# Marking the picked experts by the match's own mark, and their product on GpSimd, in a state-space scan fused with a mixture of experts

## The chip, the cores and the metric

One Trainium2 chip, one of its cores. The metric is the device time of one execution in microseconds, from the slowest (here the only) core; for each kernel the median of several executions is given. In the rows, PE is TensorE (PEld its weight loads), DVE is VectorE, ACT is ScalarE, POOL is GpSimd, SP is SyncE, which here only issues DMAs; SPq, ACTq and so on are the engines' instruction queues.

## The reference

The input x has 2 sequences of 2048 tokens with 128 features. It is normalised, and two branches that read the normalised rows are added to it:

```python
x = x + attn(xn) + ffn(xn)          # xn = layernorm(x)
# attn: a selective scan with 16 states for each of 128 features
h = dAt * h + dBt * xt[..., None]
y = einsum('bdn,bn->bd', h, Ct) + Dp * xt
# ffn: 64 experts, 8 of them for each token, and a shared expert
scores = sigmoid(xf @ router_w.T);  sfc = scores + correction_bias
# the 4 of 8 groups with the largest sum of their two best sfc stay; masked = 0 elsewhere
_, tidx = top_k(masked, 8)
tw = take_along_axis(scores, tidx);  tw = tw / (tw.sum(-1) + 1e-20) * 2.5
acc = acc + c[:, None] * (relu2(xf @ wu) @ wd)      # over the experts, c from tw
```

The change touches the routing: which 8 experts a token takes, and the sum of their scores by which the weights are divided.

## The kernel before

The 4096 tokens are worked in 8 chunks of 512. A chunk has 34 slots: 2 for the shared expert and 32 for pairs of experts. In each slot PE makes the up product U of one pair (lines 1038 to 1040, three matmuls), DVE takes its positive part times the gate (L885; L889 in the two shared slots, without a gate), ACT squares it (L715), and PE multiplies it down into DN three slots later (L1088). Two slots further the same engines carry one of the 16 states of the scan: ACT makes the decay (L685, L691), POOL multiplies the input by B into the row buffer (`inject`, L537), DVE scans (L944) and multiplies by C (L897), POOL adds that to `yacc` (L546), ACT squares the state (L707).

Everything that prepares the *next* chunk is laid into these slots by hand: each engine has a function `prep(pc, slot)` that is called after the slot's main work, and each engine runs its program in the order written. Where one engine needs another's result it waits on a semaphore, and all that is written behind the wait on that engine waits too. The part of this preparation around the change, for chunk pc inside chunk pc-1:

- slot 17.5 on DVE: `g1c` marks the groups kept, by comparing the group sums before and after the match (L852); POOL then masks the scores (slot 18, L461 and L464).
- slots 20.5 and 21 on DVE: `match_replace` writes -3e38 over each token's 8 largest masked scores (L863), and at 21.5 `picked` is found by comparing that with `masked`, entry by entry (L868).
- slot 22: DVE multiplies `picked` by `sig`, the scores, into `masked` (L872); POOL multiplies `picked` by `root` into `cc` (L477). `root` is the scores' square root: the gate enters before the square.
- slot 22.5 on DVE: the sum over the experts, `wsum` (L875).
- slot 23 on POOL, "the power" below: `wsum` scaled, to the power -1/2, and times `cc` (L483, L485, L487).
- slot 26: PE transposes `cc` (L1079), ACT copies it to `gate` (L669) and issues its DMA to DRAM (L672). The next chunk's gates are read back from there, each broadcast to 128 partitions.

SP issues the loads in one written order, and each waits for what it needs before all that stands behind it. Around a chunk's end: the gates of the old chunk's last pairs (`gates_in`, L359, which wait for DVE's L885 to have freed a buffer), x for the chunk after the next (L316), the row loads of the first two states of the new chunk (`rows`, L346, into one of 6 buffers), then the new chunk's first gates, which wait for the gate's DMA to have landed (`gate_stored`), and behind these the row load of the third state.

At the chunk's start POOL runs, in its order: inject of state 0 and of state 1 of the new chunk in the last slots of the old one, `ot` (L518), then inject of state 2 (slot 1), the power for the normalisation (L438) and the normalised x of the chunk after (`xn`, L444), which PE transposes in slot 4 (L1044).

Of the kernel before, what the change touches and what calls it, by code (L numbers as in the profile page):

```python
# [42 lines left out]
def layer_program(nc, x_in, wdt_in, bdt_in, wb_in, wc_in, alog_in, dp_in, rw_in, cbias_in,  # L43
# [47 lines left out]
    with ExitStack() as ctx:  # L91
# [126 lines left out]
        ym_done, yacc_done, carry_done, hsq_done, norm_done = (  # L218
            sem("ym_done"), sem("yacc_done"), sem("carry_done"), sem("hsq_done"), sem("norm_done"))
        zpos_ready, rest_begun = sem("zpos_ready"), sem("rest_begun")  # L220
        groups_ready, masked_ready, picked_ready = sem("groups_ready"), sem("masked_ready"), sem("picked_ready")
        dn_copied, rest_done, rest_kept, s_rest = sem("dn_copied"), sem("rest_done"), sem("rest_kept"), sem("s_rest")

        g_loaded = [sem(f"g_loaded{j}") for j in range(SBUFS)]
# [37 lines left out]

        B_POOL = [n for n in range(N)]
        LEAD = 2
        DVE_PREP = 11
        POOL_PREP = 6

        class Chain:
# [147 lines left out]
        def _(pool):  # L416
# [14 lines left out]
            def prep(pc, slot):  # L431
                chain = chains["p"]
                if slot == 1:
                    pool.wait_ge(var_ready, pc + 1)
                    alone(pool)
                    chain.then(g.tensor_scalar(vare[:, :], mv[:, :, 1], 1e-5, None, ALU.add))
                    chain.wait(True)
                    g.tensor_tensor(rstd[:, :], vare[:, :], halves[:, :], ALU.pow).then_inc(rstd_ready, 1)  # L438
                if slot == 2 and pc:
                    pool.wait_ge(rstd_ready, pc + 1)  # L440
                    wait(pool, lgt_done, pc)
                    alone(pool)
                    for k in range(KB):
                        i = g.tensor_scalar(xn[:, k, :], xs[:, k, :], mv[:, k, 0:1], rstd[:, k:k + 1],  # L444
                                            ALU.subtract, ALU.mult)
                    i.then_inc(xn_ready, 1)
                if slot == 5:
                    pool.wait_ge(xlo_ready, pc + 1)
                    pool.wait_ge(xhi_ready, pc + 1)
                    alone(pool)  # L450
                    chain.then(g.tensor_tensor(xt[:, :], x_hi[:, par(pc)].bitcast(F32),
                                               x_lo[:, par(pc)].bitcast(F32), ALU.add))

                if slot == 17:
                    pool.wait_ge(zpos_ready, pc + 1)
                    pool.wait_ge(log_done, pc + 1)
                    g.tensor_tensor(poly[:, :], poly[:, :], zpos[:, :], ALU.add).then_inc(sp_ready, 1)
                if slot == 18:
                    pool.wait_ge(groups_ready, pc + 1)
                    alone(pool)  # L460
                    chain.then(g.tensor_tensor(masked[:, :, :].rearrange("p k (g e) -> p (k g) e", g=G), sfc_g,  # L461
                                               g1c[:, :].unsqueeze(2).broadcast_to([P, KB * G, EG]), ALU.mult))
                    chain.wait(True)
                    g.tensor_scalar(masked[:, :, :], masked[:, :, :], 0.0, None, ALU.add).then_inc(masked_ready, 1)  # L464
                if slot == 19:
                    pool.wait_ge(rootq_ready, 2 * pc + 1)
                    pool.wait_ge(sig_one, pc + 1)
                    g.tensor_tensor(rootq[:, :, :], rootq[:, :, :], sig1[:, :, :], ALU.mult).then_inc(roots_done, 1)
                if slot == 21:
                    pool.wait_ge(rootq_ready, 2 * pc + 2)  # L470
                    g.tensor_tensor(root[:, :, :], root[:, :, :], rootq[:, :, :], ALU.mult).then_inc(roots_done, 1)
                if slot == 22:
                    pool.wait_ge(picked_ready, pc + 1)
                    pool.wait_ge(roots_done, 2 * pc + 2)
                    wait(pool, ct_done, pc)
                    alone(pool)
                    chain.then(g.tensor_tensor(cc[:, :, :].rearrange("p k (h s) -> p k s h", h=2),  # L477
                                               picked[:, :, :].rearrange("p k (s h) -> p k s h", h=2),
                                               root[:, :, :].rearrange("p k (s h) -> p k s h", h=2), ALU.mult))
                if slot == 23:  # L480
                    pool.wait_ge(wsum_ready, pc + 1)
                    alone(pool)
                    chain.then(g.tensor_scalar(wsum[:, :], wsum[:, :], 1e-20, 1 / 2.5, ALU.add, ALU.mult))  # L483
                    chain.wait(True)
                    chain.then(g.tensor_tensor(wroot[:, :], wsum[:, :], halves[:, :], ALU.pow))  # L485
                    chain.wait(True)
                    g.tensor_tensor(cc[:, :, :], cc[:, :, :], wroot[:, :].unsqueeze(2).broadcast_to([P, KB, E]),  # L487
                                    ALU.mult).then_inc(cc_ready, 1)
                if slot == 12:
                    pool.wait_ge(sig_ready, pc + 1)  # L490
                    alone(pool)
                    g.tensor_tensor(sfc[:, :, :], sig[:, :, :], cbias[:, :].unsqueeze(1).broadcast_to([P, KB, E]),  # L492
                                    ALU.add).then_inc(sfc_ready, 1)
                if slot == 25:
                    pool.wait_ge(dt_ready, pc + 1)
                    alone(pool)
                    g.tensor_tensor(dtx_all[:, sl(pc)], dt_all[:, sl(pc)], xt[:, :], ALU.mult).then_inc(dtx_ready, 1)
                if slot == 28:
                    if not isinstance(pc, int) or pc > 1:
                        pool.wait_ge(rest_kept, 16 * (pc - 1))  # L500
                        alone(pool)

                    g.tensor_tensor(rest[:, par(pc)], xt[:, :], dp[:, 0:1].broadcast_to([P, CT]),
                                    ALU.mult).then_inc(rest_begun, 1)
# [76 lines left out]
        def _(act_e):  # L581
# [22 lines left out]
            def prep(pc, slot):  # L604
# [56 lines left out]
                if slot == 24:  # L661
# [1 line left out]
                    alone(act_e)  # L663
                    a.activation(dt_all[:, sl(pc)], zt[:, :], ACT.Identity, scale=2.0 * DT_HALF,
                                 bias=dtmid[:, 0:1]).then_inc(dt_ready, 1)
                if slot == 26:
                    act_e.wait_ge(ct_done, pc + 1)
                    wait(act_e, gate_stored, 16 * pc)
                    a.activation(gate[:, :], M[0:E, :], ACT.Copy).then_inc(gate_ready, 1)  # L669
                    act_e.wait_ge(gate_ready, pc + 1)  # L670
                    alone(act_e)
                    act_e.dma_start(gate_rows_of(pc).rearrange("r e t -> e r t"),  # L672
                                    gate[:, :].unsqueeze(1).broadcast_to([E, GCOPIES, CT])).then_inc(gate_stored, 16)
# [95 lines left out]
        def _(dve):  # L769
# [24 lines left out]
            def prep(pc, slot):  # L794
# [48 lines left out]
                if slot == 17:  # L843
                    ch.wait(True)
                    for k in range(KB):
                        groups = slice(k * G, (k + 1) * G)
                        i = v.match_replace(out=g1b[:, groups], in_to_replace=gtop[:, k, :],
                                            in_values=g1a[:, groups], imm_value=-3.0e38)
                    ch.then(i)
                if slot == 17.5:  # L850
                    ch.wait()
                    v.tensor_tensor(g1c[:, :], g1a[:, :], g1b[:, :], ALU.not_equal).then_inc(groups_ready, 1)  # L852
                if slot in (19.5, 20):
                    if slot == 19.5:
                        dve.wait_ge(masked_ready, pc + 1)
# [4 lines left out]
                if slot in (20.5, 21):  # L860
                    ch.wait(True)
                    for k in range(KB // 2) if slot == 20.5 else range(KB // 2, KB):
                        i = v.match_replace(out=picked[:, k, :], in_to_replace=top8[:, k, :],  # L863
                                            in_values=masked[:, k, :], imm_value=-3.0e38)
                    ch.then(i)
                if slot == 21.5:
                    ch.wait()
                    v.tensor_tensor(picked[:, :, :], picked[:, :, :], masked[:, :, :],  # L868
                                    ALU.not_equal).then_inc(picked_ready, 1)
                if slot == 22:  # L870
                    dve.wait_ge(picked_ready, pc + 1)
                    ch.then(v.tensor_tensor(masked[:, :, :], picked[:, :, :], sig[:, :, :], ALU.mult))  # L872
                if slot == 22.5:
                    ch.wait()
                    v.tensor_reduce(wsum[:, :], masked[:, :, :], axis=AX.X, op=ALU.add).then_inc(wsum_ready, 1)  # L875

            def mul(c, slot):
# [156 lines left out]
        def _(pe):  # L1034
# [18 lines left out]
            def prep(pc, slot):  # L1053
# [15 lines left out]
                if slot == 10:  # L1069
                    pe.wait_ge(sig_exp, pc + 1)  # L1070
                    alone(pe)
                    three(M[:, :], proj_hi[:, 0, :], proj_lo[:, 0, :], par(pc)).then_inc(z_done, 1)
                if slot == 26:
                    pe.wait_ge(cc_ready, pc + 1)
                    pe.wait_ge(z_copied, pc + 1)
                    if pc > 1:
# [113 lines left out]
```

## Time and profile before

| | before |
|---|---|
| median of 3 runs | 571.87 us (571.67 to 572.81) |
| the profiled execution | 574.56 us, of which the span of its instructions is 572.8 us |
| PE busy | 508.6 us (89%) |
| DVE busy | 496.0 us (87%) |
| ACT busy | 470.4 us (82%) |
| POOL busy | 469.3 us (82%) |
| granted TensorE clock | 0.998 of full speed |

No engine is busy all the time and four of them are busy over 80%: the shares alone don't tell which one sets the time, and it changes within a chunk. What is waited for has to be read from the chain of waits and from the order of events in one chunk. The profiled execution is 0.5% above the median.

### The profile page before, as it was taken

To read this page: it belongs to the slowest core of one execution; us is meant where nothing else is said; L and a number is where in the kernel's file an instruction comes from. 1 tells how busy PE (TensorE), PEld (TensorE's weight loads), DVE (VectorE), ACT (ScalarE), POOL (GpSimd) and SP (SyncE) were. 2 spreads that over 40 slices of the span, in tenths; PEclk is the share of its full clock that TensorE was granted. 3 is DMA by queue.
4 is the path that set the end of the run, shared out by engine and by line. 5 is a ranking of instruction groups with operands and counts; after the bars stand their busy time and mean duration, and the time that the engine had idled before them with its cause. 6 is when DMAs were issued, how large, how long until landed. Compare 5 with 4: busy or idle time off the path is not lost.

```text
span 572.8 us, 7918 instructions
## 1 busy us (share of the span) xinstructions
PE 508.6 (89%) x1666; PEld 278.0 (49%) x1666; DVE 496.0 (87%) x1158; ACT 470.4 (82%) x922; POOL 469.3 (82%) x430
## 2 busy tenths in 40 slices
PE   2158899998898988999899998999989998999996
PEld 1034445554454545565455544555445554555552
DVE  3657899899988899899998899888998899979984
ACT  2768798799886998888986998879988889988872
POOL 2389898897888979897988978889897979968762
PEclk9999999999999999999999999999999999999999
DMA  8956865887869877987678877697769877699951
GB/s 200 326 166 229 277 258 197 318 291 259 247 191 348 276 261 232 347 271 262 247 239 307 304 264 248 197 364 264 272 216 321 300 249 246 219 318 353 317 189 37
DMA packets 65649, 149.32 MB, mean 261 GB/s; under 512 B 14048, under 2 KB 31040, under 8 KB 65600
## 3 DMA queue, kind: packets, MB, share of 16 engines
q1 hardware_dynamic: 63728, 147.07, 76.3%
q10 hardware_dynamic: 1872, 1.75, 0.9%
q14 instruction: 36, 0.29, 0.2%
q8 instruction: 13, 0.21, 0.1%
HBM read 143.03 MB, written 5.77 MB: 260 GB/s over the span
## 4 chain that ended last, share of the span: by engine, by line
POOL 28%; issue 22%; DVE 18%; PE 14%; ACT 8%; DMA 8%; SPq 1%; POOLq 1%; DVEq 0%; ACTq 0%
POOL yacc L546 10%; DMA bc_rows<-bc_dram 7%; PE DN L1088 7%; POOL bc_rows L537 6%; DVE DC L944 4%; DVE relu L885 4%; POOL xn L444 3%; DVE g L831 3%; DVE bc_rows L897 3%; PE U L1038 2%; PE U L1039 2%; PE U L1040 2%; ACT act L715 2%; POOL rstd L438 1%; POOL rest L527 1%
## 5 line engine op out<-in xcount | busy, mean ns | idle before, releaser
L1088 PE MATMUL DN<-act,down 128*128 128x512 f32 x512 | 261.9, 593 | 1.9 <-ACT act L715 1.9
L715 ACT ACTIVATE act<-relu 128x512 f32<-128x512 f32 x272 | 169.5, 623 | 44.6 <-DVE relu L885 38.3
L885 DVE SCALAR_TENSOR_TENSOR relu<-U,gate_rows 128x512 f32<-128x512 f32 x256 | 173.6, 678 | 34.0 <-PE U L1040 17.8
L546 POOL TENSOR_TENSOR yacc<-yacc,bc_rows 128x512 f32<-128x512 f32 x120 | 154.5, 1287 | 44.9 <-DVE bc_rows L897 44.9
L1038 PE MATMUL U<-x_hi,up_hi 128*128 128x512 f32 x256 | 163.4, 638 | 23.5 <-DVE relu L885 22.5
L537 POOL TENSOR_TENSOR bc_rows<-dtx_all,bc_rows 128x512 f32<-128x512 f32 x128 | 164.4, 1285 | 20.2 <-DMA bc_rows<-bc_dram 20.2
L944 DVE TENSOR_TENSOR_SCAN DC<-DC,carry,bc_rows 128x512 f32<-128x512 f32 x96 | 122.7, 1278 | 0.0
L1088 PEld LDWEIGHTS DN<-act,down 128*128 128x128 f32 x512 | 95.3, 188 | 28.7 <-ACT act L715 6.6
L1038 PEld LDWEIGHTS U<-x_hi,up_hi 128*128 128x128 f32 x256 | 48.2, 188 | 113.7 <-DVE relu L885 70.1
L1039 PE MATMUL U<-x_lo,up_hi 128*128 128x512 f32 x256 | 101.2, 395 | 0.0
L1040 PE MATMUL U<-x_hi,up_lo 128*128 128x512 f32 x256 | 101.1, 395 | 0.0
L685 ACT ACTIVATE DC<-dt_all,a 128x512 f32<-128x512 f32 x128 | 88.1, 688 | 8.2 <-ACT gate L669 0.7
L897 DVE TENSOR_TENSOR bc_rows<-DC,bc_rows 128x512 f32<-128x512 f32 x120 | 81.3, 678 | 0.0
L691 ACT ACTIVATE DC<-DC 128x512 f32<-128x512 f32 x128 | 74.4, 581 | 5.2 <-ACT gate L669 4.3
L707 ACT ACTIVATE hsq<-DC 128x512 bf16<-128x512 f32 x128 | 74.3, 581 | 0.0
L1039 PEld LDWEIGHTS U<-x_lo,up_hi 128*128 128x128 f32 x256 | 48.6, 190 | 31.0 <-issue 30.3
L1040 PEld LDWEIGHTS U<-x_hi,up_lo 128*128 128x128 f32 x256 | 48.2, 188 | 11.1
L944 DVE TENSOR_TENSOR_SCAN DC<-DC,bc_rows 128x512 f32<-128x512 f32 x32 | 39.0, 1219 | 0.6 <-ACT DC L691 0.6
L1094 PE MATMUL GR<-hsq,ones_bf 128*1 128x512 bf16 x128 | 32.8, 378 | 0.0
L831 DVE MAX8 g<-sfc 128x8 f32<-128x8 f32 x256 | 19.5, 153 | 5.2 <-POOL sfc L492 5.2
L1094 PEld LDWEIGHTS GR<-hsq,ones_bf 128*1 128x1 bf16 x128 | 8.0, 82 | 32.8 <-issue 19.7
L444 POOL TENSOR_SCALAR xn<-xs,mv,rstd 128x128 f32<-128x128 f32 x28 | 22.0, 800 | 1.5 <-POOL rstd L438 1.5
(113 smaller groups left out, 501.5 us busy)
## 6 DMA issues: line engine op xcount, KB each, us to landing
bc_rows<-bc_dram SPq DMA_DIRECT2D x128, 512.0 KB, 6.0
gate_rows<-gate_dram SPq DMA_DIRECT2D x128, 512.0 KB, 4.8
xs<-in_L_attn_x SPq DMA_DIRECT2D x8, 256.0 KB, 5.6
down<-in_L_ffn_down_w SPq DMA_DIRECT2D x8, 256.0 KB, 4.9
xr<-in_L_attn_x SPq DMA_DIRECT2D x8, 256.0 KB, 5.6
rest_kept_dram<-rest SPq DMA_DIRECT2D x8, 256.0 KB, 4.3
out<-res SPq DMA_DIRECT2D x8, 256.0 KB, 4.5
dtx_all<-in_L_ffn_up_w SPq DMA_DIRECT2D x3, 512.0 KB, 5.6
```

What stands on the lines that cost most here:

```text
L537: g.tensor_tensor(b, dtx_all[:, sl(c)], b, ALU.mult).then_inc(dbp_done, 1)
L546: g.tensor_tensor(yacc[:, :], yacc[:, :], c_rows[:, (c * N + n) % BUFS, :], ALU.add).then_inc(yacc_done, 1)
L685: a.activation(state_bank(c, n), dt_all[:, sl(c)], ACT.Tanh, scale=a16[:, n:n + 1]).then_inc(tanh_done, 1)
L691: a.activation(state_bank(c, n), state_bank(c, n), ACT.Exp, scale=16.0).then_inc(exp_done, 1)
L715: a.activation(act_at(c, slot), relu[:, slot % 2, :], ACT.Square).then_inc(sq_done, 1)
L885: v.scalar_tensor_tensor(out=relu[:, slot % 2, :], in0=U[slot % 2][:, :], scalar=0.0, in1=gate_rows[:, k // 2 % SBUFS, slot % 2, :], op0=A ...
L897: v.tensor_tensor(dst, state_bank(c, n), c_rows[:, (c * N + n) % BUFS, :], ALU.mult).then_inc(ym_done, 1)
L944: v.tensor_tensor_scan(state_bank(c, n), state_bank(c, n), b_rows[:, (c * N + n) % BUFS, :], initial, ALU.mult, ALU.add).then_inc(scan_don ...
L1038: mm(dst, hi, x_hi[:, cols], start=start, stop=False)
L1039: mm(dst, hi, x_lo[:, cols], start=False, stop=False)
L1040: return mm(dst, lo, x_hi[:, cols], start=False, stop=stop)
L1088: mm(DN[:, :], w, act_at(c, slot), start=slot == 0, stop=slot == SLOTS - 1).then_inc(down_done, 1)
```

## The change

The two compares lose their second tensor: `g1c` and `picked` are found by comparing with the constant -3e38 that the match writes (`TAKEN`), one tensor and a constant. The product of `picked` and `sig` goes from DVE to POOL, ahead of POOL's own product. A new semaphore `psig_ready` tells DVE when it is there, and DVE's sum of it is written one place later, behind the scan of slot 23. The power on POOL goes from slot 23 to 24, and the transposes of `cc` on PE and the copy and DMA of the gate on ACT from slot 26 to 27.

```diff
-        DVE_PREP = 11
+        DVE_PREP = 10
+        TAKEN = -3.0e38
...
                     alone(pool)
+                    g.tensor_tensor(masked[:, :, :], picked[:, :, :], sig[:, :, :], ALU.mult).then_inc(psig_ready, 1)
                     chain.then(g.tensor_tensor(cc[:, :, :].rearrange("p k (h s) -> p k s h", h=2),
...
-                if slot == 23:
+                if slot == 24:
                     pool.wait_ge(wsum_ready, pc + 1)
...
-                if slot == 26:
+                if slot == 27:
                     act_e.wait_ge(ct_done, pc + 1)
...
                 if slot == 17.5:
                     ch.wait()
-                    v.tensor_tensor(g1c[:, :], g1a[:, :], g1b[:, :], ALU.not_equal).then_inc(groups_ready, 1)
+                    v.tensor_scalar(g1c[:, :], g1b[:, :], TAKEN, None, ALU.is_equal).then_inc(groups_ready, 1)
...
                 if slot == 21.5:
                     ch.wait()
-                    v.tensor_tensor(picked[:, :, :], picked[:, :, :], masked[:, :, :],
-                                    ALU.not_equal).then_inc(picked_ready, 1)
-                if slot == 22:
-                    dve.wait_ge(picked_ready, pc + 1)
-                    ch.then(v.tensor_tensor(masked[:, :, :], picked[:, :, :], sig[:, :, :], ALU.mult))
-                if slot == 22.5:
-                    ch.wait()
+                    v.tensor_scalar(picked[:, :, :], picked[:, :, :], TAKEN, None, ALU.is_equal).then_inc(picked_ready, 1)
+                if slot == 23:
+                    dve.wait_ge(psig_ready, pc + 1)
                     v.tensor_reduce(wsum[:, :], masked[:, :, :], axis=AX.X, op=ALU.add).then_inc(wsum_ready, 1)
...
-                if slot == 26:
+                if slot == 27:
                     pe.wait_ge(cc_ready, pc + 1)
```

DVE, slots 22 to 24 of the first chunk, before (L885 is the gated relu, L944 the scan, L897 the product with C):

```order
L897 TENSOR_TENSOR bc_rows<-DC,bc_rows 128x512
L868 TENSOR_TENSOR picked<-picked,masked 128x256
L872 TENSOR_TENSOR masked<-picked,sig 128x256
L885 SCALAR_TENSOR_TENSOR relu<-U,gate_rows 128x512
L875 TENSOR_REDUCE wsum<-masked 128x4
L944 SCALAR_TENSOR_TENSOR DC<-DC,bc_rows 128x512
L885 SCALAR_TENSOR_TENSOR relu<-U,gate_rows 128x512
```

The same place now (lines 884, 896 and 943 are what 885, 897 and 944 were):

```order
L896 TENSOR_TENSOR bc_rows<-DC,bc_rows 128x512
L871 TENSOR_SCALAR picked<-picked 128x256
L884 SCALAR_TENSOR_TENSOR relu<-U,gate_rows 128x512
L943 SCALAR_TENSOR_TENSOR DC<-DC,bc_rows 128x512
L874 TENSOR_REDUCE wsum<-masked 128x4
L884 SCALAR_TENSOR_TENSOR relu<-U,gate_rows 128x512
```

One instruction is gone between the mark and the relu, and the sum stands behind the scan.

POOL, slots 22 to 25 of the first chunk, before (L546 adds to `yacc`, L537 is an inject):

```order
L546 TENSOR_TENSOR yacc<-yacc,bc_rows 128x512
L477 TENSOR_TENSOR cc<-picked,root 128x4x32x2
L537 TENSOR_TENSOR bc_rows<-dtx_all,bc_rows 128x512
L483 TENSOR_SCALAR wsum<-wsum 128x4
L485 TENSOR_TENSOR wroot<-wsum,halves 128x4
L487 TENSOR_TENSOR cc<-cc,wroot 128x256
L546 TENSOR_TENSOR yacc<-yacc,bc_rows 128x512
L537 TENSOR_TENSOR bc_rows<-dtx_all,bc_rows 128x512
```

The same place now (549 and 540 are what 546 and 537 were):

```order
L549 TENSOR_TENSOR yacc<-yacc,bc_rows 128x512
L479 TENSOR_TENSOR masked<-picked,sig 128x256
L480 TENSOR_TENSOR cc<-picked,root 128x4x32x2
L540 TENSOR_TENSOR bc_rows<-dtx_all,bc_rows 128x512
L549 TENSOR_TENSOR yacc<-yacc,bc_rows 128x512
L486 TENSOR_SCALAR wsum<-wsum 128x4
L488 TENSOR_TENSOR wroot<-wsum,halves 128x4
L490 TENSOR_TENSOR cc<-cc,wroot 128x256
L540 TENSOR_TENSOR bc_rows<-dtx_all,bc_rows 128x512
```

The product with the scores is new ahead of `cc`, and the three steps of the power have one more addition to `yacc` ahead of them.

## Rows read from the trace of the kernel before

**Rows 1.** The page's chain that ended last: shares of the span by engine

```profile
POOL 28%; issue 22%; DVE 18%; PE 14%; ACT 8%; DMA 8%; SPq 1%; POOLq 1%; DVEq 0%; ACTq 0%
```

**Rows 2.** A group by form: line, engine, operation, names, shapes, count | busy us, mean ns | idle

```profile
L468 POOL TENSOR_TENSOR rootq<-rootq,sig 128x256 f32<-128x256 f32 x8 | 5.8, 728 | 0.0
```

**Rows 3.** Instructions on the tile masked: durations ns min/median/max, first and last start

```profile
L872 DVE TENSOR_TENSOR masked<-picked,sig x8: 424/1374/1387, 29.3 to 485.0; 128x256 f32<-128x256 f32 x8
```

**Rows 4.** Timeline from slot 22, chunk 6: start, duration, engine, line [idle before]

```profile
484.52 0.42 DVE L868 TENSOR_TENSOR picked<-picked,masked 128x256 f32<-128x256 f32 x1
...
484.68 1.38 POOL L546 TENSOR_TENSOR yacc<-yacc,bc_rows 128x512 f32<-128x512 f32 x1 [0.79 <-DVE bc_rows L897]
...
484.97 1.37 DVE L872 TENSOR_TENSOR masked<-picked,sig 128x256 f32<-128x256 f32 x1
...
486.03 0.91 POOL L477 TENSOR_TENSOR cc<-picked,root 128x256 f32<-128x256 f32 x1
486.27 0.68 DVE L885 SCALAR_TENSOR_TENSOR relu<-U,gate_rows 128x512 f32<-128x512 f32 x1
486.87 0.40 DVE L875 TENSOR_REDUCE wsum<-masked 128x4 f32<-128x256 f32 x1
...
487.00 0.50 PE L1038 MATMUL U<-x_hi,up_hi 128*128 128x512 f32 x1 [1.11 <-DVE relu L885]
...
487.20 1.27 DVE L944 TENSOR_TENSOR_SCAN DC<-DC,carry,bc_rows 128x512 f32<-128x512 f32 x1
...
488.39 0.67 DVE L885 SCALAR_TENSOR_TENSOR relu<-U,gate_rows 128x512 f32<-128x512 f32 x1
...
489.11 0.50 PE L1038 MATMUL U<-x_hi,up_hi 128*128 128x512 f32 x1 [0.29 <-DVE relu L885]
...
489.86 0.61 POOL L487 TENSOR_TENSOR cc<-cc,wroot 128x256 f32<-128x256 f32 x1 [0.18 <-POOL wroot L485]
489.91 1.02 PE L1088 MATMUL DN<-act,down 128*128 128x512 f32 x2
...
491.46 1.02 PE L1088 MATMUL DN<-act,down 128*128 128x512 f32 x2
...
492.32 0.60 PE L1079 MATMUL M<-ident,cc 128*64 128x128 f32 x4
```

**Rows 5.** Timeline of ACT's and SP's DMA issues at the end of that chunk

```profile
493.85 0.46 ACTq L672 DMA_DIRECT2D gate_dram<-gate  x1
...
492.77 0.91 SPq L346 DMA_DIRECT2D bc_rows<-bc_dram  x2
500.61 0.53 SPq L359 DMA_DIRECT2D gate_rows<-gate_dram  x1
```

**Rows 6.** Timeline of POOL: injects at the ends of chunks 0, 1 and 5

```profile
99.52 1.28 POOL L537 TENSOR_TENSOR bc_rows<-dtx_all,bc_rows 128x512 f32<-128x512 f32 x1 [1.00 <-DMA bc_rows<-bc_dram]
...
106.88 1.28 POOL L537 TENSOR_TENSOR bc_rows<-dtx_all,bc_rows 128x512 f32<-128x512 f32 x1 [0.85 <-DMA bc_rows<-bc_dram]
...
175.07 1.27 POOL L537 TENSOR_TENSOR bc_rows<-dtx_all,bc_rows 128x512 f32<-128x512 f32 x1 [1.93 <-DMA bc_rows<-bc_dram]
...
441.43 1.28 POOL L537 TENSOR_TENSOR bc_rows<-dtx_all,bc_rows 128x512 f32<-128x512 f32 x1
```

**Rows 7.** Waits: engine, line <- waited for: us in total, times, longest

```profile
PEld M L1044 <- POOL xn L444: 11.4, 7, 3.3
```

**Rows 8.** The gate's DMA, issues of chunks 0, 4 and 2: KB, us from issue to landing

```profile
gate_dram<-gate ACTq DMA_DIRECT2D x1, 128.0 KB, 6.4
...
gate_dram<-gate ACTq DMA_DIRECT2D x1, 128.0 KB, 8.2
...
gate_dram<-gate ACTq DMA_DIRECT2D x1, 128.0 KB, 3.9
```

**Rows 9.** Timeline of the first slots: one tensor and a constant on DVE, beside POOL

```profile
11.29 1.27 DVE L785 TENSOR_SCALAR a<-dt_all 128x16 f32<-128x16 f32 x1
...
11.19 1.34 POOL L451 TENSOR_TENSOR xt<-x_hi,x_lo 128x512 f32<-128x512 f32 x1 [4.36 <-DVE x_lo L818]
```

More of the change, by code:

```diff
@@ L220, in layer_program @@
         zpos_ready, rest_begun = sem("zpos_ready"), sem("rest_begun")
-        groups_ready, masked_ready, picked_ready = sem("groups_ready"), sem("masked_ready"), sem("picked_ready")
+        groups_ready, masked_ready, picked_ready, psig_ready = (
+            sem("groups_ready"), sem("masked_ready"), sem("picked_ready"), sem("psig_ready"))
         dn_copied, rest_done, rest_kept, s_rest = sem("dn_copied"), sem("rest_done"), sem("rest_kept"), sem("s_rest")
@@ L847, in prep @@
                         i = v.match_replace(out=g1b[:, groups], in_to_replace=gtop[:, k, :],
-                                            in_values=g1a[:, groups], imm_value=-3.0e38)
+                                            in_values=g1a[:, groups], imm_value=TAKEN)
                     ch.then(i)
@@ L863, in prep @@
                         i = v.match_replace(out=picked[:, k, :], in_to_replace=top8[:, k, :],
-                                            in_values=masked[:, k, :], imm_value=-3.0e38)
+                                            in_values=masked[:, k, :], imm_value=TAKEN)
                     ch.then(i)
```

## The prediction, made before the changed kernel ran

> **What bounds the kernel now.** I read the page's chain of waits first, since four engines are busy over 80% of the span and shares decide nothing. POOL leads it with 28%, and DVE and PE follow [rows 1]: the limit changes hands within a chunk. So I followed one chunk in the timeline and took from it three facts.
>
> First, slot 22 is DVE's. In the timeline from 484.52 [rows 4] DVE makes the mark, then the product with the scores, which lasts 1.37; PE meanwhile stands 1.11 for the relu that comes behind (487.00) and 0.29 for the next one (489.11). The product is the same 256 columns with the same two SBUF operands as the mark ahead of it, which takes 0.42. Its fastest of eight took 424 ns and the median 1374 [rows 3]: the fast one is in the first slots, the slow ones in the seven loops. What the reader is to see is who runs beside it: POOL's addition begins at 484.68 and ends at 486.06, and DVE's product ends at 486.34, one 0.42 after POOL let go or a little less. The product waits about 0.95 for GpSimd; I take that as the cause, from the times alone.
>
> Second, from there to the chunk's end PE and DVE go in step, and the row loads of the next chunk's first two states are issued by SP as soon as DVE's relu of slot 25 frees a gate buffer (492.77 [rows 5]).
>
> Third, at the chunk's end the time passes to DMAs and POOL. The gate's write is issued at 493.85; SP's first gate load of the new chunk, which waits for that write, goes at 500.61 [rows 5]; behind it is the row load of state 2. POOL waits for that row before its third inject (0.85 and 1.93 in the first two of four such ends), and then makes `xn`, for which PE waits in each of seven chunks [rows 6, 7]. At the ends of chunks 2 and 5 the third inject doesn't wait (441.43 [rows 6]): there the gate's write was issued ahead of the row loads and landed early (3.9 at chunk 2 [rows 8]). So a gain at slot 22 counts as far as it moves the row loads **and** the gate's landing.
>
> **The change, part by part.** All times are us.
>
> *DVE, slots 22 to 24.* From the mark to the relu of slot 24 it is now 488.39 - 484.52 = 3.87: mark 0.45, product 1.30, relu 0.60, sum 0.33, scan 1.19, as the starts in rows 4 give them. Of these the product goes away. What remains is mark, relu and scan, 2.24 if the mark keeps its 0.45. Then DVE waits for POOL's product, a new wait, with the sum and all later relus queued behind it: POOL's addition holds it to 486.03, that is 1.51 after the mark; 256 columns with two operands take POOL 0.73 [rows 2], which gives 2.24, and about 0.1 for the hand-over (PE's 487.00 is 0.13 behind the relu's end at 486.87). So the sum starts at 2.34 and the relu at 2.67: the gain is **1.2**. The bounds are near: if POOL's product came in time and the mark took nothing like 0.45 but 0.28, 2.07 + 0.33 = 2.40, a gain of 1.47; if the hand-over cost twice as much, 1.1. A faster mark alone gives nothing, since POOL's product ends last. No row shows the mark with a constant beside an idle POOL; 0.45 (as now) and 0.28 (an estimate, if it streamed at twice the pace) are the ends, and little hangs on which.
>
> *Does PE take it up?* Its down products end at 485.9 in this place, and the relu it waited for till 486.87 would end at 485.6. So PE starts at about 485.9 instead of 487.00, stands some 0.2 for the relu of slot 24 and is then 1.2 ahead.
>
> The Trainium skill speaks against the move: GPSIMD Engine Reference, section 4.1, wants elementwise products on VectorE, GpSimd being about twice as slow with two inputs. By that rule 0.73 takes the place of 0.42, and with eight of them on the path the time would be some 2.5 longer. The trace agrees on the two durations (0.73 and 0.42) but not on the price, because in the loops VectorE's product costs 1.3.
>
> *POOL.* It gains the product (0.73) and loses the 0.1 by which its addition is stretched now (1.38 against 1.28): about 0.65 later from slot 22 on. At the end of chunk 0, where it has least room, it waited 1.00 and 0.85 for two DMAs [rows 6], together 1.85, so it is ready at least 1.2 ahead of today's third inject, and the row decides. The marks of the groups (32 columns) I cost at nothing: slot 17.5, an operand less.
>
> *The power a slot later, the transposes a slot later.* `cc` is done at 490.47 and PE takes it at 492.32 [rows 4]. It comes later by 0.65 and one addition of 1.25, so at 492.4 at most. PE's place moves by a slot, 491.46 - 489.91 = 1.55, less the 1.2 gained: 492.67. That is just enough; queued behind this wait on PE are all its matmuls, but if it is late by a few tenths PE loses only what it then waits less for `xn`. The gate's write is issued 0.35 later than now, with ACT's order in an odd slot about 0.4.
>
> *When does the gate land?* The row loads start 1.2 earlier, the write 0.4 later, so it stands behind both in every chunk. At chunk 4's end it was issued behind the rows and took 8.2; at chunk 2's end it was ahead of them and took 3.9 [rows 8]. I read this as a write that lands when the row loads ahead of it are through. Then its landing follows the rows, 1.2 earlier less what it passed before. Ends of chunks 1, 3 and 4: 1.15 each. Chunk 0, where it was issued between the two row loads and took 6.4 [rows 8]: 0.35. Chunks 2 and 5, where it was first and will be last: 0, since POOL's third inject had room there (between -0.3 and 0.3). Chunk 6, whose successor prepares nothing and runs at PE's pace: the whole 1.2.
>
> *The first slots.* There the product costs 0.42 and nothing runs beside it; POOL's takes 0.73: **0.3** longer, ahead of everything.
>
> Sum: 3 x 1.15 + 0.35 + 0 + 1.2 - 0.3 = **4.7**. The profiled execution has 574.56 (span 572.8 and 1.8 around it), so 569.9; that execution is 2.7 above the median 571.87, and against the median it is **567.2**.
>
> **The rivals.**
>
> *A, the gate's write is slower (other side).* The write may take its time from its own issue, whatever the rows do. Place: the end of each chunk. If it takes what the four writes now started with the rows take on average (7.6; their first is 6.4, their last 8.2 [rows 8]), it lands 0.4 later at four ends (1.6) and at the two ends where it went first (3.9 in one) it costs about 1 each, an estimate: 3.7 + 0.4 less what POOL's third inject has in hand there. With -1.2 for the last chunk and 0.3 at the start that is +2.7: **574.6**. It decides from about 6.9 upwards; my forecast needs about 6.3. For it: the write has never been wholly behind two row loads. Against: 3.9 and 8.2 for the same bytes are no constant.
>
> By the Trainium skill, DMA: Bandwidth & Descriptors, section "Queues, rings and completion order", each DMA engine takes queues in turn, packet by packet. By that, SP's rows would not hold up ACT's write, and the landing would go with its own issue as in A; the 8.2 does not look like it.
>
> *B, the mark waits for GpSimd.* A compare with a constant need not be free of the port: a DVE operation on one tensor and a constant, 16 columns, took 1.27 while POOL ran an addition [rows 9]. Now the mark starts as POOL still waits for DVE (484.52 against 484.68), and goes first. If it came second it would wait about 1.3, which is the product's price over again: no gain in the loops, 0.3 lost at the start, **572.2**. Against: it stands right behind L897, whose end POOL waits for, as today.
>
> The Trainium skill, SBUF - State Buffer, section "Who interferes with whom", has it so: `tensor_scalar` may use the pair of ports shared with GpSimd, and who starts first keeps it. The last rows agree (1.27 beside 1.34).
>
> *C, the ends hold.* If DMA or POOL keeps the six ends where they are, only the last chunk's 1.2 is left, less 0.3: **571.0**.
>
> **How the numbers follow.** Forecast 567.2 (563.5 to 570.5 by itself): 0.70. A 574.6: 0.10. B 572.2: 0.08. C 571.0: 0.12. The lower end is 1.2 at all seven ends less 0.3, 8.1, so 563.8, taken to 563.5; the upper is B with 0.3 of spread. A is left out. A measurement of this kernel tells about 0.2% from no change, 1.1: faster is below 570.7, slower above 573.0. The forecast, a little of C and less the forecast's own poor end make 0.73 faster; B, most of C and a rest 0.16 same; A and a little 0.11 slower.
>
> **What would show it.** DVE's sum some 2.3 behind the mark and the relu of slot 24 at 2.7; PE's 1.11 gone; no DVE operation of 1.37 left in slot 22; POOL's busy time up by about 5, DVE's down by about 10. At the chunks' ends: SP's row loads earlier against slot 22 by 1.2, and the gate's write landing within half a microsecond of the second row load. It is wrong if the mark takes over 1 (B), if the write lands later than now against slot 22 while the rows land earlier (A), or if PE stands at the transposes of `cc`.

## The result and the profile after

The changed kernel takes **568.21 us** in the median (565.6 to 571.08, 12 executions) against 572.29 us for the kernel before (12 executions beside it): a ratio of **0.9928**, 95% interval [0.9912, 0.9945]. That is 4.1 us less, or 0.7%. The profiled execution has 569.49 us with a span of 567.7; that of before had 574.56 and 572.8, so between the two profiles it is 5.1. The forecast was 4.7 less.

The page of the changed kernel, busy times and the chain that ended last:

```profile
PE 508.1 (90%) x1666; PEld 279.1 (49%) x1666; DVE 485.4 (86%) x1150; ACT 468.6 (83%) x922; POOL 472.4 (83%) x438
...
POOL 44%; issue 26%; PE 14%; DVE 13%; DMA 2%; POOLq 1%; ACT 0%; SPq 0%; DVEq 0%; ACTq 0%
```

DVE lost 10.6 us of work (496.0 before), POOL gained 3.1 (469.3). Ten microseconds off an engine gave four: the shares of busy time tell no more than that. In the chain, POOL's part went from 28% to 44% and the DMAs' from 8% to 2% [rows 1].

The groups by form around the change, in the changed kernel (line, engine, operation, names, shapes, count | busy us, mean ns | idle before and what ended it):

```profile
L479 POOL TENSOR_TENSOR masked<-picked,sig 128x256 f32<-128x256 f32 x8 | 5.9, 739 | 0.6 <-DVE picked L871 0.6
L480 POOL TENSOR_TENSOR cc<-picked,root 128x256 f32<-128x256 f32 x8 | 5.9, 739 | 0.0
...
L874 DVE TENSOR_REDUCE wsum<-masked 128x4 f32<-128x256 f32 x8 | 3.4, 420 | 1.7 <-POOL masked L479 1.3
...
L871 DVE TENSOR_SCALAR picked<-picked 128x256 f32<-128x256 f32 x8 | 2.3, 283 | 0.0
```

No operation of 1.37 us is left in slot 22 [rows 3]. POOL's product takes 739 ns, as its neighbour of the same shape did before [rows 2]; the mark by a constant takes 283 ns.

The timeline of the changed kernel from slot 22 in chunk 6, the place of [rows 4] (start us, duration us, engine, line, idle before):

```profile
480.70 0.28 DVE L871 TENSOR_SCALAR picked<-picked 128x256 f32<-128x256 f32 x1
...
480.86 1.28 POOL L549 TENSOR_TENSOR yacc<-yacc,bc_rows 128x512 f32<-128x512 f32 x1 [0.77 <-DVE bc_rows L896]
480.90 0.68 DVE L884 SCALAR_TENSOR_TENSOR relu<-U,gate_rows 128x512 f32<-128x512 f32 x1
...
481.50 1.28 DVE L943 TENSOR_TENSOR_SCAN DC<-DC,carry,bc_rows 128x512 f32<-128x512 f32 x1
...
481.63 0.65 PE L1037 MATMUL U<-x_hi,up_hi 128*128 128x512 f32 x1
...
482.10 0.74 POOL L479 TENSOR_TENSOR masked<-picked,sig 128x256 f32<-128x256 f32 x1
...
482.87 0.42 DVE L874 TENSOR_REDUCE wsum<-masked 128x4 f32<-128x256 f32 x1
...
483.21 0.68 DVE L884 SCALAR_TENSOR_TENSOR relu<-U,gate_rows 128x512 f32<-128x512 f32 x1
...
487.61 0.91 SPq L348 DMA_DIRECT2D bc_rows<-bc_dram  x2
487.69 0.61 POOL L490 TENSOR_TENSOR cc<-cc,wroot 128x256 f32<-128x256 f32 x1 [0.18 <-POOL wroot L488]
...
490.26 0.46 ACTq L675 DMA_DIRECT2D gate_dram<-gate  x1
```

Read it from the mark, 480.70. The first relu starts 0.20 later, not 1.75 as before (486.27 less 484.52). PE, which stood 1.11 there, doesn't wait. The scan ends at 482.78 and POOL's product at 482.84: DVE and POOL arrive within 0.06 of each other, and the sum starts 2.17 after the mark. The relu of slot 24 starts at 2.51, before at 3.87: 1.36 gained. The row loads are issued at 6.91 after the mark, before at 8.25 [rows 4, 5]; the gate's write at 9.56, before at 9.33.

The waits of the changed kernel (engine, line <- waited for: us in total, times, longest):

```profile
PEld M L1078 <- POOL cc L490: 18.9, 8, 16.7
...
PEld M L1043 <- POOL xn L446: 15.3, 7, 3.1
...
POOL bc_rows L540 <- DMA bc_rows<-bc_dram: 13.5, 9, 2.4
...
DVE wsum L874 <- POOL masked L479: 1.3, 3, 1.0
```

The new wait, the last line, costs 1.3 in all, 1.0 of it in the first slots. PE's wait for `xn` rose from 11.4 [rows 7] to 15.3: what PE gained in slot 22 it partly gives back at the chunk's end. These are the waits of PE's weight loads; the matmuls' own idle time there is 6.1 before and 9.5 now. Several of the experiments that follow are about that end.

### The profile page after: what moved, and what is told of

Read it like the earlier page. It is cut to its first block, busy times and chain, and to the rows that moved or that the text cites. A ratio compares the mean times of both kernels' runs of the same rounds, so it can differ in the third digit from the quotient of the medians.

```text
span 567.7 us, 7918 instructions
## 1 busy us (share of the span) xinstructions
PE 508.1 (90%) x1666; PEld 279.1 (49%) x1666; DVE 485.4 (86%) x1150; ACT 468.6 (83%) x922; POOL 472.4 (83%) x438
## 3 DMA queue, kind: packets, MB, share of 16 engines
q10 hardware_dynamic: 1872, 1.75, 0.9%
## 4 chain that ended last, share of the span: by engine, by line
POOL 44%; issue 26%; PE 14%; DVE 13%; DMA 2%; POOLq 1%; ACT 0%; SPq 0%; DVEq 0%; ACTq 0%
POOL yacc L549 15%; POOL bc_rows L540 9%; PE DN L1087 7%; POOL xn L446 3%; DVE g L834 3%; DVE relu L884 3%; DVE bc_rows L896 2%; PE U L1037 2%; PE U L1038 2%; PE U L1039 2%; DVE DC L943 2%; POOL xt L453 2%; POOL rstd L440 1%; DMA bc_rows<-bc_dram 1%; POOL ot L521 1%
## 5 line engine op out<-in xcount | busy, mean ns | idle before, releaser
L549 POOL TENSOR_TENSOR yacc<-yacc,bc_rows 128x512 f32<-128x512 f32 x120 | 153.8, 1282 | 43.5 <-DVE bc_rows L896 43.5
L1037 PE MATMUL U<-x_hi,up_hi 128*128 128x512 f32 x256 | 164.0, 641 | 15.3 <-DVE relu L884 13.6
L1039 PEld LDWEIGHTS U<-x_hi,up_lo 128*128 128x128 f32 x256 | 48.2, 188 | 11.1
```

What stands on the lines that cost most here:

```text
L549: g.tensor_tensor(yacc[:, :], yacc[:, :], c_rows[:, (c * N + n) % BUFS, :], ALU.add).then_inc(yacc_done, 1)
L1037: mm(dst, hi, x_hi[:, cols], start=start, stop=False)
L1039: return mm(dst, lo, x_hi[:, cols], start=False, stop=stop)
```

## Experiments

All times are medians beside executions of the kernel before on the same chip. The first four kernels stood beside 572.53, the next four beside 572.28, the last beside 572.35.

### Is the product slow because GpSimd runs? `pool_waits`, `marks_alone`

The kernel before, with the product left on DVE, but POOL's addition of slot 22 held until it is through (the main lines; `prod_done` is a new semaphore that the product raises):

```diff
+                    if slot == 22 and c < NCH - 1:
+                        pool.wait_ge(prod_done, c + 2)
```

> The kernel before, its product on DVE, but GpSimd's addition of slot 22 waits until that product is done. If the product is slow because GpSimd has the port: it takes 0.42 in all eight places, the relu of slot 24 starts 3.0 us after the mark instead of 3.87, GpSimd is 0.7 later, and the time is 568 to 570.5. If it is slow for another reason: it stays at 1.37, GpSimd loses 1.7 in each chunk on top, and the time is 574 or more.

And the kernel before, with both marks by the constant and nothing else changed:

```diff
-                    v.tensor_tensor(g1c[:, :], g1a[:, :], g1b[:, :], ALU.not_equal).then_inc(groups_ready, 1)
+                    v.tensor_scalar(g1c[:, :], g1b[:, :], -3.0e38, None, ALU.is_equal).then_inc(groups_ready, 1)
...
-                    v.tensor_tensor(picked[:, :, :], picked[:, :, :], masked[:, :, :],
-                                    ALU.not_equal).then_inc(picked_ready, 1)
+                    v.tensor_scalar(picked[:, :, :], picked[:, :, :], -3.0e38, None, ALU.is_equal).then_inc(picked_ready, 1)
```

> The kernel before with the two marks found by the constant, the product left on DVE and everything in its old slot. If the product's wait for GpSimd is what slot 22 costs: the mark takes 0.28 instead of 0.42, the product begins that much earlier and still ends when GpSimd's addition ends, so its 1.37 grows to about 1.5, and the time stays within 1 us of before (571.3 to 573). If the operand taken from the marks brings the gain: most of the 4 us, 568 to 569.5.

Instructions on the tile `masked` (durations in ns, minimum/median/maximum), first in the kernel where POOL waits, then in the one with the marks alone:

```profile
L876 DVE TENSOR_TENSOR masked<-picked,sig x8: 424/425/425, 29.4 to 477.1; 128x256 f32<-128x256 f32 x8
```

```profile
L871 DVE TENSOR_TENSOR masked<-picked,sig x8: 426/1400/1405, 29.2 to 482.8; 128x256 f32<-128x256 f32 x8
```

With POOL held back the same product, on the same engine, takes 0.42 in all eight places, against 1.37 in seven of them before [rows 3]. So the prediction's reading, made from times alone, is shown: those 0.95 us were a wait for GpSimd, which the trace books as duration. The marks alone start the product 0.13 earlier and it then lasts 0.03 longer, not 0.13 as expected, since beside a mark by the constant POOL's addition is itself 0.10 shorter (1.28 against 1.38). That kernel takes 572.09, ratio 0.9989 [0.9978, 1.0]: nothing, or one part in a thousand.

This is as the Trainium skill has it (SBUF - State Buffer, section "Who interferes with whom"): a DVE instruction with two SBUF inputs contends with GpSimd's reads, and issue order decides who is held up. The trace agrees, 425 ns against 1374 by the order alone.

The kernel in which POOL waits takes 566.29, ratio 0.9901 [0.9886, 0.9917]. That is better than I expected of it, and better than the change itself, whose power and gate stand a slot later (what that cost is measured below). With the power and the gate in the same slots the move to POOL and the new marks give 7.7 (`no_slot_later` below) and the order alone 6.2: the order of two instructions was worth most of what moving one of them to the other engine gives.

### What does the new mark give? `product_alone`

The changed kernel with both marks from two tensors, as before.

> The changed kernel with both marks found from two tensors again. If the product's move brings the gain: 567.5 to 569.5, like the changed kernel, since GpSimd's product ends last in slot 23 whatever the mark takes. If the marks bring it: 571 to 573.

568.95, ratio 0.9944 [0.9927, 0.9961]; the intervals of this kernel and of the whole change overlap. Its timeline at the place shown above:

```profile
478.50 0.41 DVE L871 TENSOR_TENSOR picked<-picked,masked 128x256 f32<-128x256 f32 x1
478.66 1.40 POOL L549 TENSOR_TENSOR yacc<-yacc,bc_rows 128x512 f32<-128x512 f32 x1 [0.77 <-DVE bc_rows L897]
...
480.79 0.42 DVE L875 TENSOR_REDUCE wsum<-masked 128x4 f32<-128x256 f32 x1
```

The sum starts 2.29 after the mark, with the constant 2.17. The difference, 0.12, comes through POOL: its addition, which begins 0.16 behind the mark, takes 1.40 beside the mark with two tensors and 1.28 beside the one with a constant. Seven times 0.12 is 0.8; the ratios of the two kernels differ by 0.0016, or 0.9. So nearly all of the gain is the product's move; the mark's share is too small to be told from none by the times, and is seen in the trace alone.

### Was the later slot needed? `no_slot_later`

The changed kernel with the power back in slot 23, the transposes and the gate's copy back in slot 26.

> The changed kernel with the power, the transposes and the gate's copy back in slots 23, 26 and 26. If the slot is a precaution: GpSimd has cc ready 6.4 us after the mark and PE comes for it at about 6.5, PE waits under 0.2; the gate's write is issued 1.3 us earlier against the mark and lands with the row loads, 0 to 0.5 earlier: 565.5 to 568.5. If the slot was needed: PE stands at the transposes for 0.5 or more in each chunk and the relus behind it are late: 570 to 572.

564.86, ratio 0.9872 [0.9858, 0.9886]: 3.3 us less than the change as it was made. Its timeline at the transposes of `cc`:

```profile
481.19 0.61 POOL L490 TENSOR_TENSOR cc<-cc,wroot 128x256 f32<-128x256 f32 x1 [0.18 <-POOL wroot L488]
...
481.85 0.36 PEld L1078 LDWEIGHTS M<-ident,cc 128*64 128x64 f32 x4 [0.64 <-POOL cc L490]
...
483.42 0.46 ACTq L675 DMA_DIRECT2D gate_dram<-gate  x1
```

Neither of the two ranges that I expected holds: the time is below both, though PE's weight loads do wait there, 0.64 in each chunk, where in the changed kernel they wait 0.3 (and 0.24 before). That wait is cheap: PE's earlier matmuls are still running, and in the chunks the matmuls themselves show no idle time before the transposes in either kernel. And the gate's write goes out 7.99 after the mark (475.43) instead of 9.56. Take the ends of chunks 0 to 5, which another mark follows. At three of them the write is then issued 0.1 to 0.9 ahead of the second row load and lands 1.3 to 2.0 ahead of it, and the third inject comes at 21.2 to 21.6 after the mark; at a fourth, issued 0.05 ahead, it lands 0.5 ahead and the inject comes at 22.9. In the changed kernel it comes at 22.4 to 23.6 at all six. Placing a step so that its consumer never waits cost more than the wait.

### Does the gate's write land with the row loads? `gate_28`

The changed kernel with the gate's copy and write one slot later still (28 instead of 27). If a write takes its time from its own issue, it lands later by as much.

> The changed kernel with only ACT's copy of the gate and its DMA one slot later again, in slot 28. If the write lands when the row loads ahead of it are through: it is issued 1.5 later, lands within 0.5 of the second row load as before, its own time falls from 6.3 to about 5, and the whole stays at 567.5 to 570. If its time counts from its own issue (the rival A of the prediction): landing and third inject 1.5 later at six ends, 575 to 578.

568.44, ratio 0.9931 [0.9912, 0.995], against 568.21 for the change: the same. The gate's write at the end of chunk 0 (KB, us from issue to landing), in the changed kernel and in this one:

```profile
gate_dram<-gate ACTq DMA_DIRECT2D x1, 128.0 KB, 5.8
```

```profile
gate_dram<-gate ACTq DMA_DIRECT2D x1, 128.0 KB, 3.9
```

Issued 1.35 later it landed 0.55 earlier, 15.46 after the mark instead of 16.01. Over all seven ends the landing, counted from the mark, moved by between 1.05 earlier and 1.27 later, on average 0.2 earlier, where every write was issued 1.3 to 1.4 later. Over the seven ends the write takes 5.4 to 7.5 in the changed kernel and 3.7 to 5.9 here, and in both it lands 0.2 to 0.4 behind the second row load every time. So behind the rows a write's landing goes with the rows and not with its own issue: rival A's mechanism falls, and the price that the prediction took from its few rows holds.

The DMA packets show where the write waits. The queues of the changed kernel at the end of chunk 6 (queue, kind: packets, MB, share of 16 engines), from 490.2 to 493.4, with the write issued at 490.26, and from 493.4 to 493.6; q10 carries the write, q1 SP's loads:

```profile
q1 hardware_dynamic: 261, 0.95, 92.3%
...
q1 hardware_dynamic: 18, 0.05, 61.3%
q10 hardware_dynamic: 9, 0.02, 23.6%
```

For 3.2 us after its issue no packet of the write runs. Over the seven ends its first packet starts 12.8 to 13.7 after the mark in the changed kernel and 12.6 to 13.6 here, whenever the write was issued. What holds the packets back till then is not shown.

### What holds the third inject? `before_row2`, `after_row2`, `noslot_row2`

SP issues the row load of the new chunk's third state behind the first gate load, and so behind the landing of the gate's write. Three kernels issue that row load first: the kernel before, the changed one, and the changed one without the later slot.

```diff
-                    if n:
+                    if n >= 2:
+                        if n == 2:
+                            gates_in(c, 0)
```

> The kernel before, with one swap in SP's order: the row load of state 2 stands ahead of the new chunk's first gate load and no longer behind the gate's landing. If that queue place sets the chunk's end: the third inject follows GpSimd's own work and gains what it waits now at four ends (0.85, 1.93, 1.16, 1.80), 5.7 in all: 565.5 to 568.5. If GpSimd or PE sets the ends anyway: within 1 of before, 571 to 573.5.

> The changed kernel with the same swap. There the third inject waits 1.2 to 1.8 at every one of six ends, and GpSimd is ready 21.3 after the mark: if the queue place sets the ends, 5 to 9 less than the changed kernel, 559.5 to 563.5. If the ends are set elsewhere: 567 to 569.5.

> The kernel with the product on GpSimd, the marks by the constant and the power, transposes and gate in their old slots, with the swap in SP's order. If the swap takes the gate's landing off the chunk's end, the slot of the gate no longer matters there: the third inject comes 21.3 after the mark at all ends, as with the swap in the changed kernel, 559.5 to 562.5, a gain of 2 to 5 on the same kernel without the swap (564.9). If the earlier gate and the swap are worth the same wait twice or nothing more: 563.5 to 566.

The kernel before gains 2.65 from it (569.63, ratio 0.9949 [0.9935, 0.9963]), the changed one 7.0 (561.22, ratio 0.9804 [0.9789, 0.9818]). Together the two changes give 11.1, apart 4.1 and 2.65. Without the later slot the time with the row load moved is 561.26, ratio 0.9803 [0.9787, 0.9818]: once no row load stands behind the gate's landing, the slot of the gate no longer matters. So most of what the two changes give together beyond their sum is the later slot's cost, which the moved row load takes away: with the gate in its old slot they give 7.7 and 2.65 apart and 11.0 together, 0.7 more than the sum, which the intervals don't tell from none. These two are the fastest of all that ran, 2% below the kernel before and 1.2% below the changed one.

POOL's timeline at the end of chunk 4: `ot`, then the third inject, first in the changed kernel, then in the changed kernel with the row load moved:

```profile
368.51 1.29 POOL L521 TENSOR_TENSOR ot<-rest,yacc 128x512 f32<-128x512 f32 x1 [0.20 <-POOL yacc L549]
371.35 1.27 POOL L540 TENSOR_TENSOR bc_rows<-dtx_all,bc_rows 128x512 f32<-128x512 f32 x1 [1.54 <-DMA bc_rows<-bc_dram]
```

```profile
363.23 1.28 POOL L523 TENSOR_TENSOR ot<-rest,yacc 128x512 f32<-128x512 f32 x1 [0.20 <-POOL yacc L551]
364.47 1.27 POOL L542 TENSOR_TENSOR bc_rows<-dtx_all,bc_rows 128x512 f32<-128x512 f32 x1
```

In the changed kernel the third inject waits for its row at all seven ends; with the row load moved POOL runs through from `ot`, and the inject starts 21.2 after the mark at five of the ends of chunks 0 to 5, and 21.9 at one.

For the kernel before I had expected 565.5 to 568.5, and missed. PE's waits for `xn` say why, in the kernel before with the row load moved, and then in the changed one with it moved:

```profile
PEld M L1046 <- POOL xn L446: 4.9, 3, 3.2
```

```profile
PEld M L1045 <- POOL xn L448: 5.6, 7, 3.0
```

Without the change of slot 22 PE is the late one: it waits for `xn` in three places instead of seven [rows 7]. From the third inject to the next mark then goes 43.4 to 44.4 at five of six ends, where it was 42.9 to 43.5 at all six. POOL's gain stops at PE, as in the change alone PE's gain stops at POOL. That is the sense in which the two ends of a chunk hold each other; by the times above, it is a small one.

### Is GpSimd's making of the product worth anything by itself? `poolwaits_marks_row2`

The kernel before with the product left on DVE, POOL's addition held, both marks by the constant, and the row load moved.

> The kernel before with the product left on VectorE, GpSimd's addition of slot 22 held until the product is through, both marks by a constant, and SyncE issuing the third state's row load ahead of the first gate load. Question: once VectorE no longer waits for the port, is anything gained by having GpSimd make the product? Theory 'only the port wait was worth something': mark 0.28 and product 0.42 on VectorE, together 0.70, against mark 0.28 plus 1.89 of standing until GpSimd's product is there, so VectorE and PE are further ahead than in the changed kernel; GpSimd's rest ends some 0.4 later after the mark than in before, its third inject at 21.2 to 21.5 after the mark, and with 43.1 to 43.4 from there to the next mark a chunk takes 64.5 to 64.8: 560.5 to 563, the same as the changed kernel with the row load moved (561.2). Rival 'GpSimd's making of the product is itself worth something' (VectorE is the bound after slot 22): over 563.5.

562.26, ratio 0.9823 [0.9794, 0.9853], beside 0.9803 [0.9787, 0.9818] for `noslot_row2`, the version with POOL's product in the same slots: 1.0 us more. The intervals of the ratios overlap, but the executions do not (562.03 to 562.64 against 560.81 to 561.61). The traces lean the same way. DVE's mark, first relu and the relu of slot 24 in chunk 6, with the product on DVE between the first two, then with the product on POOL:

```profile
473.30 0.28 DVE L874 TENSOR_SCALAR picked<-picked 128x256 f32<-128x256 f32 x1
...
473.97 0.68 DVE L890 SCALAR_TENSOR_TENSOR relu<-U,gate_rows 128x512 f32<-128x512 f32 x1
...
476.08 0.67 DVE L890 SCALAR_TENSOR_TENSOR relu<-U,gate_rows 128x512 f32<-128x512 f32 x1
```

```profile
472.58 0.29 DVE L873 TENSOR_SCALAR picked<-picked 128x256 f32<-128x256 f32 x1
...
472.77 0.69 DVE L886 SCALAR_TENSOR_TENSOR relu<-U,gate_rows 128x512 f32<-128x512 f32 x1
...
475.09 0.68 DVE L886 SCALAR_TENSOR_TENSOR relu<-U,gate_rows 128x512 f32<-128x512 f32 x1
```

With POOL's product the relu of slot 24 starts 2.51 after the mark, with DVE's 2.78, though the first slots go 0.5 faster with DVE's. So of the 11 us about 10 come without POOL making the product: nearly all that paid was that DVE no longer waits for GpSimd, and either way to get there does. Up to about 1 us may be POOL's making of the product. The prediction weighed a rule of the Trainium skill against the move (GPSIMD Engine Reference, section 4.1: elementwise products on VectorE). The changed kernel is faster than the kernel before, against that rule; this one says that keeping to the rule costs at most about 1 us here, once GpSimd's addition starts second.

## Why the prediction was right, and where it wasn't

**The total.** 4.7 forecast; 4.1 by the medians, 5.1 between the profiles. The time, 568.2, is 1.0 above the 567.2 given, and inside the forecast's own range. (The upper end that the prediction works out, B with 0.3 of spread, comes to 572.5; where its 570.5 comes from it doesn't say.)

**Slot 22.** The cause was right: the product's 1.37 was 0.42 of work and 0.95 of waiting. (The product ends 0.28 behind POOL's addition at every one of seven places in the kernel before, where the prediction read "one 0.42 after POOL let go or a little less".) The gain there is 1.36 where 1.2 was taken and 1.1 to 1.47 given as bounds. Two terms were off by a little. POOL's product starts 1.40 after the mark (482.10 less 480.70), not 1.51: the sum kept POOL's addition at its stretched length, though the part on POOL takes that 0.1 off. And the hand-over from POOL to DVE took 0.03 (482.84 to 482.87), not 0.1. The mark took 0.28, the lower of the two ends, and not the 0.45 of the sum. "A faster mark alone gives nothing" was not quite right, since it is what frees POOL's addition, by 0.12.

**The first slots.** 0.3 forecast. POOL's product starts there 0.50 after the mark and DVE's sum 1.25 after it, where it was 0.92 (29.80 less 28.88): 0.33. The first mark of the loops comes 0.24 later.

**POOL.** Later by 0.65, said the prediction; its last product ahead of the new chunk's injects (`rest`) ended 14.80 after the mark instead of 14.37, so 0.43 later, and its busy time rose by 3.1, not 5. It gained the product's 0.74 and lost the stretch of its addition, 0.10, as reckoned, but also that of `cc`, which the sum left out: 0.91 in [rows 4], now 0.74. Together 0.47.

**The chunk's ends.** Here the sum was right and its parts were not. Measured as the start of the third inject after the mark, the gains at the ends of chunks 0 to 5 are -0.19, 1.95, 0.35, 0.77, 0.53 and 0.49, together 3.90; forecast were 0.35, 1.15, 0, 1.15, 1.15 and 0, together 3.80. The last chunk gave 1.31, forecast 1.2. The mechanism held at every end: the write landed 0.2 to 0.4 behind the second row load, seven times of seven. But how long two row loads and a write take varies by over a microsecond from end to end (the write 5.4 to 7.5), and one number for it, from three rows, could not say which end would gain what. The mean of the seven writes is 6.3, the figure that the forecast needed, which is much of why the sum came out. At the ends of chunks 2 and 5 the write landed 2.7 and 1.5 later than before, and the third inject still came earlier by 0.35 and 0.49, because before it was the first row that was late there. At the end of chunk 0 the write landed 0.3 later. So by its letter the sign given for rival A (the write later, the rows earlier) was met at three ends; it could not tell A from the forecast, which itself has the write go from first to last at two of them. That the errors nearly cancel is partly luck.

For A the prediction says that the write has never been wholly behind two row loads. Its own rows show that it has: at the end of chunk 6 both row loads were issued from 492.77 on, within 0.91, and the write at 493.85 [rows 5]; it took 6.7 and landed 0.15 ahead of the second row. That row already spoke for the forecast.

**The later slot.** "That is just enough" was read as a virtue: the prediction priced a `cc` that comes late, and found it cheap, but didn't price the reverse, the gate's write going out earlier if the slot stayed where it was. That was worth 3.3 us. The step that names ends 2 and 5 ("where it was first and will be last") had the cause in hand. The last of the signs of being wrong, that PE stands at the transposes, is met for PE's weight loads only, which wait 0.3 now and waited 0.24 before; the matmuls do not stand.

**The rivals.** A, the write timed from its own issue, fell with `gate_28`. B, the mark waiting for GpSimd, did not happen in the loops (281 to 284 ns, seven times), but its mechanism is real. In the first slots, where an operation of POOL begins 0.18 ahead, the other mark by a constant, of 32 columns, takes 1.12, where it takes 0.17 in the loops (the one with two tensors took 1.12 there too, in the kernel before); timeline of the changed kernel:

```profile
22.70 1.26 POOL L459 TENSOR_TENSOR poly<-poly,zpos 128x512 f32<-128x512 f32 x1 [4.19 <-ACT poly L648]
22.88 1.12 DVE L855 TENSOR_SCALAR g1c<-g1b 128x32 f32<-128x32 f32 x1
```

In slot 21.5 the mark begins 0.16 ahead of POOL. The kernel is on the good side of this by 0.16 us. C, the ends hold, would have left 0.9; over four times that came.

## What to carry to other kernels

An operation whose durations fall into two heaps (here 0.42 and 1.37 for the same shape) may be one that waits inside its record: look at who runs beside it, and try first to change which of the two starts first. A step that is moved back so that nobody waits for it may itself be what a queue further on waits for: price the move at both ends. And where two paths meet at each chunk's end, measure the cures together and one by one: 4.1 and 2.65 apart gave 11.1 together, but most of what looked like two cures helping each other was one cost, the later slot's 3.3, that the second cure removes.

## What the runs showed of the hardware

An addition on GpSimd took 1.40 us beside a VectorE compare with two tensors that began 0.16 earlier, and 1.28 beside one with a constant: the hold-up goes both ways. In the other order VectorE's product took 1.37 to 1.40 instead of 0.42, so the order in which the two start was worth 0.95 against 0.12.

A compare of 256 columns with a constant took 283 ns, with a second tensor 418. The Trainium skill has a faster mode for operations on one tensor (VectorE: DVE Perf Modes, section "Mode 2×_2P — use both read ports for one tensor"). The trace agrees in the direction, by a factor of 1.5, and the 32-column mark that took 1.12 us beside GpSimd shows that such an operation is not free of GpSimd.

A write of 128 KB issued behind two loads of 512 KB landed 0.2 to 0.4 us after the second of them at all fourteen chunk ends of two kernels, whether it was issued 0.7 to 2.1 us behind the second load's issue or 2.0 to 3.4. Ahead of its first packet lay 3.1 to 4.3 us in the one kernel and 1.7 to 2.7 in the other; where the write was issued ahead of both loads (chunk 2, kernel before) it was 1.5. The Trainium skill (DMA: Bandwidth & Descriptors, section "Queues, rings and completion order") has each DMA engine take its queues in turn; the write's packets did not take turns with the loads' from its issue on, and what held them back no run showed.
